# A four-layer graph network kernel: a target factor folded into the edge weights, and last-stage gathers without a bounds check

### What does this kernel compute?

```python
def _layernorm(x, eps=1e-05):
    m = jnp.mean(x, axis=-1, keepdims=True); v = jnp.var(x, axis=-1, keepdims=True)
    return (x - m) / jnp.sqrt(v + eps)

# layer 0: dinv[s] * w * dinv[d] * (x @ W)[s] summed over the target, batch norm, relu
# layer 1: basis-decomposed relational messages times a tanh attention, summed over the target, relu
# layer 2: three passes of
norm = deg_inv_sqrt[row] * edge_weight * deg_inv_sqrt[col]
for _ in range(NUM_LAYERS):
    msg = norm[:, None] * out[row]
    agg = jax.ops.segment_sum(msg, col, num_segments=num_nodes)
    out = jnp.clip(agg * ALPHA + res, 0.0, 1.0)
# layer 3: tensor-product messages of x[src], summed over the target
x = _layernorm(x + _L0_gnn_ref(x, ...)); x = _layernorm(x + _L1_gnn_ref(x, ...))
x = _layernorm(x + _L2_gnn_ref(x, ...)); x = _layernorm(x + _L3_gnn_ref(x, ...))
```

### What was edited?

- `dinv` and `dis`, the factors of the target, are multiplied into the edge weight once, in the set-up, so the products with them after the sums of layer 0 and of each pass of layer 2 go.
- In H the rows of the sources themselves are stored behind the table of O3 (`store_own`), lost pointers are turned to them, and the gathers have no limit.
- In B VectorE scales (`layer_norm`), GpSimd only adds the carries, all of them first.
- In R VectorE's reciprocal moves behind the next pair's `dots`; GpSimd's scaling is written at the head of the next pair's turn.

```diff
+            def store_own(c):
+                if c >= 4:
+                    sp.wait_ge(gathered["H"][c % RING], GATHER * ((c - 4) // RING + 1))
+                sp.wait_ge(own_set, c + 1)
+                view = tab_o3[ROWS * BLOCK:].rearrange("(c p t) f -> c p t f", p=128, t=PT)[c]
+                sp.dma_start(view, Z[:, c, :, SRC:DST]).then_inc(own_out[c % 4], 16)
...
+                if name == "O3":
+                    for c in range(LAG + 1):
+                        store_own(c)
                 rounds_of(name, sp, o_round)
+            for c in range(LAG + 1, PAIRS):
+                store_own(c)
...
             pool.wait_ge(heads_kept, 1)
-            for c in range(4):
-                complete(c)
-            for c in range(PAIRS):
-                pool.wait_ge(root_b, c + 1)
-                by_side = yr_b[c % RING][:, :].rearrange("p (t h) -> p t h", h=2).unsqueeze(3).broadcast_to([128, PT, 2, D])
-                nc.gpsimd.tensor_tensor(Z[:, c, :, SRC:].rearrange("p t (h f) -> p t h f", f=D), paired(yc_b[c % RING]), by_side,
-                                        ALU.mult).then_inc(stored["B"], 1)
-                complete(c + 4)
+            for c in range(PAIRS - 1):
+                carry_of = gl[:, 0, c].unsqueeze(1).broadcast_to([128, PT, D])
+                nc.gpsimd.tensor_tensor(msg[:, :, :], over(later[:, c]), carry_of, ALU.mult)
+                pool.drain()
+                nc.gpsimd.tensor_tensor(P[:, c], P[:, c], msg[:, :, :], ALU.add).then_inc(pair_added, 1)
+                pool.drain()
+            pool.sem_inc(pair_added, 1)
...
             for c in range(PAIRS - 1):
+                if c:
+                    scale_r(c - 1)
                 center_r(c)
                 if c + AHEAD < PAIRS:
                     gather_r(c + AHEAD)
-                scale_r(c)
+            scale_r(PAIRS - 2)
...
             for c in range(PAIRS):
-                pool.wait_ge(own_set, c + 1)
+                pool.wait_ge(own_out[c % 4], 16 * (c // 4 + 1))
                 landed("H", c)
-                gather("H", tab_o3, i_ptr, c, lambda t: Z[:, c, t, SRC:DST], ROWS * BLOCK - 1)
+                gather("H", tab_o3[0:ROWS * BLOCK + PAIR * (c + 1)], i_ptr, c, lambda t: Z[:, c, t, SRC:DST])
...
-            v.tensor_scalar(dis[:, :, :], dis[:, :, :], ALPHA, None, ALU.mult)
-            v.tensor_scalar(dinv[:, :, :], dinv[:, :, :], -1.0, None, ALU.mult)
-            settle()
+            v.scalar_tensor_tensor(dis[:, :, :], dis[:, :, :], ALPHA, weight, ALU.mult, ALU.mult)
+            v.scalar_tensor_tensor(endinv[:, :, :], endinv[:, :, :], -1.0, dinv[:, :, :], ALU.mult, ALU.mult)
+            settle()
+            v.scalar_tensor_tensor(dinv[:, :, :], dinv[:, :, :], -1.0, weight, ALU.mult, ALU.mult)
...
-                    v.tensor_copy(col(i_ptr, c), extra(c, 0))
-                    v.tensor_scalar(lost[:, 0], extra(c, 0), float(ROWS * BLOCK - 1), None, ALU.is_gt)
+                    v.tensor_scalar(gone[:, :], extra(c, 0), float(ROWS * BLOCK - 1), None, ALU.is_gt)
...
+                    v.tensor_tensor(lost[:, 1], lost[:, 0], extra(c, 0), ALU.add)
+                    settle()
+                    v.scalar_tensor_tensor(col(i_ptr, c), gone[:, :], float(ROWS * BLOCK), lost[:, 1], ALU.mult, ALU.add)
...
-                    v.tensor_tensor(msg2[:, :, :], am, over(col(dinv, c)), ALU.mult)
-                    settle()
-                    v.tensor_copy(chunk(P, c), msg2[:, :, :])
...
-            def center_b(c, j):
-                w = yc_b[j]
-                v.tensor_reduce(ysum[:, :], y[:, :], AX.X, ALU.add)
-                settle()
-                v.tensor_scalar(ysum[:, :], ysum[:, :], 1.0 / D, None, ALU.mult)
-                settle()
...
-                v.reciprocal(yr_b[j][:, :], ystd[:, :]).then_inc(root_b, 1)
+            def b_round(r):
+                for j in range(RING):
+                    c = RING * r + j
+                    layer_norm("B", c, both(c)).then_inc(stored["B"], 1)
+                    settle()
...
                     sum_over_blocks(c)
-                    if c:
-                        dve.wait_ge(std_set["R"], c)
-                        v.reciprocal(yr[:, 0:PT], ystd[:, 0:PT]).then_inc(root_set, 1)
                     sum_out(c)
...
                         dots(c + 1)
+                        invert(c - 1)
...
                         sum_out(c)
-                        v.tensor_tensor(agg[:, :, :], agg[:, :, :], over(col(dis, c)), ALU.mult)
                         for k in dense:
                             dense_spread2(k)
-                        settle()
```

More of the change, by code:

```diff
@@ L170, in build @@
         ysum, yvar, ystd, yr = (sb(n, [128, 2 * PT]) for n in ("ysum", "yvar", "ystd", "yr"))
-        yc_b = (yc, wide[:, 2 * PAIR:2 * PAIR + 2 * PT * D].rearrange("p (t f) -> p t f", f=D))
-        yr_b = (yr, sb("yr2", [128, 2 * PT]))
         sw = sb("sw", [128, PT])
         lost = sb("lost", [128, 2, PT])
+        gone = sb("gone", [128, PT])
         own_sum, own_var, own_std, own_r = (sb(n, [128, PT]) for n in ("own_sum", "own_var", "own_std", "own_r"))
@@ L209, in build @@
         stx_in = [sem(f"stx_in{q}") for q in range(2)]
+        own_out = [sem(f"own_out{q}") for q in range(4)]
         first_in = [sem(f"first_in{c}") for c in range(FIRST)]
         aug_out = [sem(f"aug_out{q}") for q in range(2)]
-        (heads_set, heads_out, pair_added, heads_kept, root_b, gram_done, gram_read, mean_done, vv_set, square_done, spread_in, spread_out, bn_set, table3_set) = (sem(n) for n in (
-            "heads_set heads_out pair_added heads_kept root_b gram_done gram_read mean_done vv_set square_done spread_in spread_out bn_set table3_set").split())
+        (heads_set, heads_out, pair_added, heads_kept, gram_done, gram_read, mean_done, vv_set, square_done, spread_in, spread_out, bn_set, table3_set) = (sem(n) for n in (
+            "heads_set heads_out pair_added heads_kept gram_done gram_read mean_done vv_set square_done spread_in spread_out bn_set table3_set").split())
         def each(what, passes):
@@ L378, in store_table @@
                 hold(sp, stored[name], c + 1)
-                view = table.rearrange("(c p t) f -> c p t f", p=128, t=PT)[at(c)]
+                view = table[0:ROWS * BLOCK].rearrange("(c p t) f -> c p t f", p=128, t=PT)[at(c)]
                 sp.dma_start(view.rearrange("c p t f -> (c p) t f"), rows).then_inc(tabled[name][j], 16)
+            def store_own(c):
[4 more added lines that the diff above has]
+                sp.dma_start(view, Z[:, c, :, SRC:DST]).then_inc(own_out[c % 4], 16)
             def dense_rows(t, k):
@@ L475, in _ @@
                 gather("A", aug[0:N], i_src, c, lambda t: Z[:, c, t, 0:AUG])
[L477 to L486, removed]
-            pool.wait_ge(heads_kept, 1)
-            for c in range(4):
-                complete(c)
-            for c in range(PAIRS):
-                pool.wait_ge(root_b, c + 1)
-                by_side = yr_b[c % RING][:, :].rearrange("p (t h) -> p t h", h=2).unsqueeze(3).broadcast_to([128, PT, 2, D])
-                nc.gpsimd.tensor_tensor(Z[:, c, :, SRC:].rearrange("p t (h f) -> p t h f", f=D), paired(yc_b[c % RING]), by_side,
-                                        ALU.mult).then_inc(stored["B"], 1)
-                complete(c + 4)
+            pool.wait_ge(heads_kept, 1)
+            for c in range(PAIRS - 1):
[5 more added lines that the diff above has]
+            pool.sem_inc(pair_added, 1)
             for q in range(2):
@@ L602, in _, with root @@
             nc.scalar.activation(st[:, 4], st[:, 3], ACT.Sqrt, bias=eps[:, 0:1]).then_inc(spread_out, 1)
-            def root(name, c, n=2 * PT, yc=yc):
+            def root(name, c, n=2 * PT):
                 for h in range(2):
@@ L642, in b_round @@
                         fetch_b(c + 2)
-                    root("B", c, 2 * PT, yc_b[j])
+                    root("B", c)
             rounds(act, b_round)
@@ L897, in _ @@
             settle()
-            v.tensor_scalar(dis[:, :, :], dis[:, :, :], ALPHA, None, ALU.mult)
-            v.tensor_scalar(dinv[:, :, :], dinv[:, :, :], -1.0, None, ALU.mult)
+            v.scalar_tensor_tensor(dis[:, :, :], dis[:, :, :], ALPHA, weight, ALU.mult, ALU.mult)
+            v.scalar_tensor_tensor(endinv[:, :, :], endinv[:, :, :], -1.0, dinv[:, :, :], ALU.mult, ALU.mult)
             settle()
+            v.scalar_tensor_tensor(dinv[:, :, :], dinv[:, :, :], -1.0, weight, ALU.mult, ALU.mult)
             for c in range(PAIRS - 1):
-                v.scalar_tensor_tensor(later[:, c], home[:, c], PAIR * (c + 1) - 0.5, dinv[:, c], ALU.is_gt, ALU.mult)
+                v.tensor_scalar(later[:, c], home[:, c], PAIR * (c + 1) - 0.5, None, ALU.is_gt)
             for k in range(6):
@@ L1012, in back_out @@
                 settle()
-                v.transpose(flat(am), afm)
+                v.transpose(flat(P[:, c]), afm)
                 settle()
@@ L1019, in a_round @@
```

(37 more changed lines are left out.)

### What does the profiler show before the change?

How to read it: one execution, slowest core, us unless ns; L and a number is a source line. 1 busy time by engine, 2 the same in 40 slices (tenths; PEclk the granted TensorE clock), 3 DMA queues, 4 the chain that set the end, 5 groups by cost and what they waited for, 6 DMA issues and landing times.

```text
span 2749.8 us, 22499 instructions
## 1 busy us (share of the span) xinstructions
PE 970.3 (35%) x5713; PEld 684.1 (25%) x5713; DVE 1744.6 (63%) x3728; ACT 459.3 (17%) x931; POOL 1934.2 (70%) x2016
## 2 busy tenths in 40 slices
PE   0360000011158487777633333332132024433331
PEld 0350000011147354444322222221022012221221
DVE  4200000288869387778878888888788858866752
ACT  0120000000026233333211111111221101111100
POOL 6777777777734677777457776776777557777776
PEclk9985555555558788888855555555555556766665
DMA  5980000011102111111022222222122200000000
GB/s 112 208 265 10 2 2 2 9 15 14 15 9 33 55 32 36 36 36 36 23 53 64 60 58 64 57 64 62 33 51 52 42 9 8 7 7 7 8 8 9
DMA packets 191198, 115.06 MB, mean 42 GB/s; under 512 B 143281, under 2 KB 170690, under 8 KB 191105
## 3 DMA queue, kind: packets, MB, share of 16 engines
q1 hardware_dynamic: 128897, 92.70, 12.3%
q0 software_dynamic: 56448, 21.37, 5.6%
q10 hardware_dynamic: 5760, 0.02, 0.1%
HBM read 70.36 MB, written 48.83 MB: 43 GB/s over the span
## 4 chain that ended last, share of the span: by engine, by line
POOL 47%; issue 22%; DVE 18%; POOLq 5%; DVEq 4%; ACT 2%; PE 2%; DMA 1%; SPq 0%; ACTq 0%
POOL Z L442 26%; POOL P L442 7%; POOL aug L468 7%; POOL out L557 7%; DVEq L793 4%; POOLq L507 1%; DVE turned_ L919 1%; DVE banks L1234 1%; DVE banks L1244 1%; DVE msg L941 1%; DVE wide L1263 1%; DVE dsum L1232 1%; DVE dsum L1250 1%; DVE dvar L1238 1%; DVE msg L1330 1%
## 5 line engine op out<-in xcount | busy, mean ns | idle before, releaser
L442 POOL DMA_INDIRECT P<-tab_o,i_safe x392 | 387.1, 987 | 150.1 <-issue 122.7
L442 POOL DMA_INDIRECT Z<-tab_o,i_ptr x196 | 205.6, 1049 | 97.6 <-issue 59.5
L442 POOL DMA_INDIRECT Z<-tab_b,i_ptr x196 | 203.1, 1036 | 66.5 <-issue 62.0
L442 POOL DMA_INDIRECT P<-tab_r,i_safe x196 | 192.1, 980 | 71.5 <-issue 61.1
L557 POOL DMA_INDIRECT out<-P,i_out x196 | 196.8, 1004 | 59.7 <-issue 59.7
L442 POOL DMA_INDIRECT Z<-aug,i_src x196 | 192.6, 982 | 63.1 <-issue 61.1
L442 POOL DMA_INDIRECT Z<-x,i_dst x196 | 186.8, 953 | 68.3 <-issue 61.7
L1421 PE MATMUL banks<-wide 128*32 128x33 f32 x784 | 45.7, 244 | 532.0 <-DVE wide L1046 532.0
L468 POOL DMA_INDIRECT aug<-trow,i_aug x196 | 190.0, 969 | 61.1 <-issue 61.1
L1020 DVE TENSOR_TENSOR sw<-scal,Z 128x14 f32<-128x14 f32 x14 | 2.8, 199 | 340.1 <-DMA Z<-aug,i_src 340.1
L1518 PE MATMUL bank<-idn,dx 128*128 128x128 f32 x200 | 52.5, 427 | 402.3 <-DMA dx<-x 402.3
(11 more groups left out here) (295 smaller groups left out, 3207.0 us busy)
## 6 DMA issues: line engine op xcount, KB each, us to landing
aug<-wide SPq DMA_DIRECT2D x31, 450.0 KB
dx<-x SPq DMA_DIRECT2D x40, 320.0 KB, 3.1
out<-wide SPq DMA_DIRECT2D x40, 320.0 KB, 2.2
wide<-x SPq DMA_DIRECT2D x31, 400.0 KB
wide<-etype SPq DMA_DIRECT2D x13, 896.0 KB, 5.0
tab_o<-P SPq DMA_DIRECT2D x28, 224.0 KB, 2.0
P<-tab_o,i_safe POOLq DMA_INDIRECT x392, 2.4
Z<-x,i_dst POOLq DMA_INDIRECT x196
```

The costliest lines, as they stand in the source:

```text
L442: nc.gpsimd.indirect_dma_start(to(t), None, table, bass.IndirectOffsetOnAxis(ap=index[:, c, t:t + 1], axis=0), bounds_check=limit, oob_is_ ...
```

### How fast was the old version?

| | |
|---|---|
| median of 3 runs | 2746.66 us (2746.39 to 2748.49) |
| profiled execution / its span | 2751.52 us / 2749.8 us |
| GpSimd busy | 1934.2 us (70%), 2016 instructions |
| VectorE busy | 1744.6 us (63%), 3728 |
| TensorE busy | 970.3 us (35%), mean granted clock 0.633 |
| ScalarE busy | 459.3 us (17%) |
| chain that ended last | POOL 47%, issue 22%, DVE 18% |

### What did the forecast say?

The prediction took each stage to be bound by its pacing engine and summed what these lose: 11 + 9.8 + 2.4 + 0.7 + 7 + 2.5 + 0.8 = 34.2 us off 2746.7, so 2712.5 us, between 2703 and 2726.

### Did it help?

Run time went down by 1.2%.

The changed kernel takes 2714.24 us, median of 4 runs (2711.01 to 2714.96), beside 2747.57 us of the kernel before on the same chip (2746.39 to 2750.84): ratio 0.9875, 95% interval 0.9857 to 0.9892, so 1.25% or 33.3 us faster. The forecast was 2712.5 us.

A forecast was written before the change was run, and what follows sets the result against it.

The forecast's parts named there:

- The way of adding up: Whole kernel: the change is worth the sum of what it takes from each stage's pacing engine, 34.2 us.
- last stage: GpSimd issues gathers and scatters without pause; 196 gathers without the check, each 55 to 65 ns less: -11 us.
- relational stage: Second normalising stage: GpSimd paces, VectorE's later reciprocal helps only the last rounds: -2.5 us.
- first normalising stage: VectorE at about 6.2 us a pair throughout, first pairs slowed 2 to 3 us in all by the carries: -7 us.
- row stage's tail: End of the row stage: loses a multiply and a copy, gains small index work: -0.8 us.
- output passes: A multiply of 0.7 us with drain leaves each of 42 rounds: -2.4 first, -0.7 second, -9.8 us third pass.
- The way to the other side: Last stage: gathers wait some 4 us for own-row stores on 11 pairs, check's removal saves nothing: about 2767 us; slower, chance 0.02.

### Why was the prediction right, and where it was not?

The kernel before took 2747.6 us and the changed one 2714.2; 2712.5 was forecast. The way of adding up, stage by stage what the pacing engine loses, held. That the sum came so close is in part luck: by the traces the terms of the last stage and of the relational stage were 5.3 and 3.8 us too small, that of the first normalising stage with the row stage's tail 5.5 us and those of the output passes 1.0 us too large.

**Main cause.** The largest part is that the gathers of the last stage lost their limit, the check that skips a lane whose index lies behind the table. GpSimd issues 28 gathers and scatters a pair there without pause, so what one costs counts in full. A gather took 1.00 us undisturbed with the limit and 0.94 without, 1049 and 972 ns on average, and the stage got 16.3 us shorter. Put alone into the kernel before, this part gave 19.2 us (2728.3 us); with only the limit put back, and set so that no lane is skipped, the kernel took 2723.7 us, 9.5 more, and the stage 12.3 more. So a limit costs these 12.3 of the stage's 16.3 us even where it skips no lane; the other 4.0 us, half in gathers and half in scatters, are not parted into skipped lanes and chance. The forecast had 11 us, from the mean of the row stage's gathers. That mis-sized the term: the means of the two kinds of gather that it started from are 67 ns apart (13.1 us for 196 gathers), it took 55 to 65 of them, and 77 were gained. Besides the 0.06 us of each undisturbed issue, fewer were stretched, 28 of 196 by over 0.03 us where it had been 39; why fewer, no run shows.

**The output passes.** The forecast: 0.7 us off each of 42 rounds, full value (9.8 us) only in the third pass, where VectorE paces, 2.4 in the first, whose gathers would soon pace, 0.7 in the second. The traces show 9.1, 2.4 and 0.4. With a multiply put back in all 42 rounds the third pass took 8.1 us more, the first 1.1 more and the second 0.9 less. By the traces the mechanism holds: 8 to 12 of the 29 us of removed work counted, nearly all in the third pass. The kernel's time, which rose by only 5.3 us, doesn't confirm the size.

**The relational stage.** The forecast: GpSimd paces, and the later reciprocal helps only the last rounds, 2.5 us. The stage gave 6.3 us, and with the reciprocal back where it was the kernel took 2719.9 us, 5.7 more. All of it lies in the last rounds, as forecast (76.9 us from GpSimd's eleventh centring to the end against 84.1; ahead of that a pair keeps its 32.4 us), but the term was mis-sized. The prediction gives no working for its 2.5 us, which is about what one round gains. Two rounds had waited: in the old order VectorE stood 4.8 us in one for ScalarE's square root and 2.25 us in the next, there behind a table load of 1.28 us, against 1.5 us in all in the new order, and the scaling that GpSimd then began stretched VectorE's next instructions from 0.79 to 1.42 us.

**The first normalising stage.** Here the step failed. The forecast: VectorE's pair falls to 6.2 us throughout, GpSimd's additions (of the carries, all issued at once) cost the first pairs 2 to 3 us in all, 7 us gained. The stretch gave 2.3 us with the row stage's tail (forecast 0.8) in it, and with the whole old stage put back the kernel took 2713.9 us, no more than with the new one. From VectorE's first centring to its fourteenth it was 89.5 us before and 88.4 after, where 6.2 us a pair and 2.5 us for the additions make 83.1. Three things ate the gain. The two GpSimd instructions of an addition hit VectorE as hard as they had before: its centring of two inputs took 2.80 and 2.64 us beside them and 1.16 without, and those pairs 8.3 and 7.7 us; with the additions left out they took 6.3 (3.5 us in all). The first pair took 8.6 us, and still 8.4 with the additions left out; before its round went on, TensorE's products and ScalarE's copies of them stood on the chain of work that the stage's end waited for, 28 of these products took 5.9 us at a granted clock of 0.50 of full speed, its lower level. And the ten late pairs ran at 6.1 to 6.6 us, 1.8 us in all over 6.2; twice TensorE's products of one pair, 5.6 and 4.7 us long at a granted clock of 0.57 and 0.68 instead of 3.3 at 1.00, stood on that chain (0.80 for the whole stretch, 0.79 before). That the clock is why the late pairs run over 6.2 us is not shown by a run. So VectorE took over about as much as it was relieved of.

The Trainium skill, "SBUF — State Buffer", section on who interferes with whom, says that VectorE and GpSimd share one pair of ports as an exclusive lock, and that a VectorE instruction with two inputs in the buffer contends with a GpSimd instruction that reads the buffer. The trace agrees: the centring with two such inputs went from 1.16 to 2.80 us beside additions that read it, while the sum of one input beside an addition stayed at 1.09 us.

**The way to the other side.** The prediction's worst case was 2767 us: the last stage's gather waits some 4 us for the store of own rows on 11 pairs, and dropping the limit saves nothing, as all 128 rows are now fetched. (Its sum, 2746.7 - 23 + 44, is 2767.7.) Neither came: the idle time between two issues stayed 0.30 us, and the gathers' sum fell from 205.6 to 190.4 us.

**Left open.** Leaving the additions out gave 9.8 us in the kernel's time and 3.1 us in the stretch where they stood; the other 6.7 us have no cause on record. Single stretches that nobody touched vary by 2 us between profiles, so the terms under 3 us are not settled one by one.

### What carries over to other kernels?

Where GpSimd issues indirect transfers back to back, give every index a valid row (here by storing the fallback rows behind the table) and drop the limit: 0.06 us an issue undisturbed, 0.07 to 0.08 on average. Removed work of another engine counts only in the stages that it paces, so sum it by stage. Before work is moved between VectorE and GpSimd, price both sides beside each other and not alone: here a balanced exchange gave nothing in the kernel's time.

### What did the runs show of the hardware?

- The length of an undisturbed gather issue depends on whether it has a limit, and not on whether lanes are skipped: 1.00 us with one, whether lanes fall out (the kernel before) or none do, and 0.94 without.
- Fetching all 128 rows instead of those in the table raised the bytes of GpSimd's queue from 21.37 to 23.80 MB and cost no time that the traces show: with a limit the last stage took 529.1 us with lanes skipped and 525.1 with all rows fetched.
- A reciprocal of 128x14 that costs 0.24 us held up VectorE for 45.2 us in 12 rounds by its place; 33 us of that went with a move of a few lines, and some 6 of them shortened the kernel.
